# Transposing two of eight attention weight tiles on VectorE and through HBM in place of TensorE

**Profile.** The page is one execution under the profiler, slowest core; times in us unless marked ns, Lnnn a source line. Parts: engine busy times, 40 slices in busy tenths (PEclk is TensorE's granted clock), DMA queues, the critical chain, the costliest instruction groups (busy, mean ns, idle before and its releaser), DMA issues.

```text
span 402.1 us, 6805 instructions
## 1 busy us (share of the span) xinstructions
PE 384.7 (96%) x2237; PEld 316.9 (79%) x2237; DVE 287.2 (71%) x555; ACT 242.4 (60%) x446; POOL 207.7 (52%) x151
## 2 busy tenths in 40 slices
PE   4969999999999999999999999999999999989996
PEld 2547688888888888888888888888888766679996
DVE  3769788869895989598868968885977434206564
ACT  1468667747774777566765756774776247464440
POOL 0076737825781587267636744682575131057560
PEclk9999999999999999999999999999999999999999
DMA  4910230010001001000100010001001335026786
GB/s 112 360 57 2 92 145 0 2 52 0 0 10 42 0 0 52 0 0 0 52 0 0 0 52 0 0 0 54 2 0 27 104 91 115 2 52 158 198 220 210
DMA packets 7647, 22.76 MB, mean 57 GB/s; under 512 B 1808, under 2 KB 2576, under 8 KB 7408
## 3 DMA queue, kind: packets, MB, share of 16 engines
q0 software_dynamic: 1952, 9.13, 9.7%
q1 hardware_dynamic: 4384, 12.77, 8.9%
q10 hardware_dynamic: 1296, 0.66, 0.6%
HBM read 14.17 MB, written 4.19 MB: 46 GB/s over the span
## 4 chain that ended last, share of the span: by engine, by line
PE 75%; DVE 9%; ACT 8%; issue 5%; DMA 1%; POOL 1%; DVEq 0%; ACTq 0%
PE PS L400 58%; PE PS L480 9%; PE PS L538 5%; ACT E L877 3%; PE PS L525 2%; DVE ETL L1176 2%; DVE NMX L1161 1%; ACT ETH L886 1%; DVE XTF L1125 1%; DVE HNL L1188 1%; DMA MISC<-in_misc 1%; ACT HNH L860 1%; DVE T L1198 1%; DVE GS L1094 0%; ACT E L908 0%
## 5 line engine op out<-in xcount | busy, mean ns | idle before, releaser
L1476 POOL TENSOR_TENSOR E<-E,RI 128x1024 f32<-128x1024 f32 x64 | 124.7, 1948 | 104.6 <-DVE RI L1166 104.6
L877 ACT ACTIVATE E<-PS,NMX 128x1024 f32<-128x1024 f32 x64 | 71.5, 1118 | 43.4 <-DVE NMX L1161 43.3
L886 ACT ACTIVATE ETH<-PS 128x512 fp32r<-128x512 f32 x128 | 69.6, 597 | 35.3 <-PE PS L480 34.9
L1161 DVE TENSOR_REDUCE NMX<-PS 128x1 f32<-128x1024 f32 x64 | 77.9, 1217 | 14.6 <-PE PS L400 14.5
L1176 DVE TENSOR_TENSOR ETL<-PS,ETH 128x512 fp32r<-128x512 f32 x128 | 82.0, 682 | 4.6 <-ACT ETH L886 3.8
L480 PE MATMUL PS<-MISC,E 128*128 128x128 f32 x512 | 67.4, 274 | 3.7 <-POOL E L1476 2.7
L480 PEld LDWEIGHTS PS<-MISC,E 128*128 128x128 f32 x512 | 58.7, 140 | 15.0 <-POOL E L1476 5.9
L400 PE MATMUL PS<-ETH,VH 128*128 128x512 f32 x128 | 54.2, 423 | 0.2 <-DVE ETL L1176 0.2
L400 PE MATMUL PS<-ETH,VL 128*128 128x512 f32 x128 | 50.3, 393 | 0.0
L400 PE MATMUL PS<-ETL,VH 128*128 128x512 f32 x128 | 50.0, 391 | 0.0
L400 PE MATMUL PS<-KH,QH 128*128 128x512 f32 x128 | 41.5, 405 | 1.7 <-ACT E L877 1.2
(11 more groups left out here) (187 smaller groups left out, 705.8 us busy)
## 6 DMA issues: line engine op xcount, KB each, us to landing
XTF<-in_xt SPq DMA_DIRECT2D x8, 512.0 KB, 3.3
GX<-X POOLq DMA_DIRECT2D x8, 512.0 KB, 4.6
X<-in_x SPq DMA_DIRECT2D x7, 512.0 KB, 8.0
out<-X SPq DMA_DIRECT2D x7, 512.0 KB, 4.7
ETH<-in_synh POOLq DMA_DIRECT2D x1, 1024.0 KB, 5.1
ETH<-in_gam POOLq DMA_DIRECT2D x1, 900.4 KB, 9.2
ANH<-in_anah POOLq DMA_DIRECT2D x1, 896.0 KB, 5.1
ANL<-in_anal POOLq DMA_DIRECT2D x1, 896.0 KB, 6.8
```

Source lines behind the costliest of these rows:

```text
L877: act.activation(E[:, (t % 4) * N:(t % 4 + 1) * N], s_bank(t), ACT.Exp, bias=NMX[:, t % 2:t % 2 + 1], accum_out=RS[:, t % 4:t % 4 + 1]).th ...
L886: act.activation(et[:, h, 4 * k:4 * k + 4, i * P:(i + 1) * P], bank(ET_BANK + k).rearrange("p (j n) -> p j n", j=4), ACT.Copy).then_inc(s[ ...
L1161: dve.tensor_reduce(NMX[:, t % 2:t % 2 + 1], s_bank(t), AX.X, ALU.max, negate=True)\
L1476: TT(e, e, RI[:, t % 4:t % 4 + 1].broadcast_to([P, N]), ALU.mult)\
```

**Starting point.**

| | before |
|---|---|
| time, median of 3 runs | 403.53 us |
| span of the profiled execution | 402.1 us |
| TensorE matmul busy | 384.7 us (96%) |
| VectorE busy | 287.2 us (71%) |
| ScalarE busy | 242.4 us (60%) |
| GpSimd busy | 207.7 us (52%) |
| VectorE busy in 168 to 204 us, inside the loop | 30.42 of 36.00 us |
| TensorE's share of the chain that ended last | 75% |

**Task.**

```python
hn = group_norm(x) * norm_w + norm_b           # 16 groups
q, k, v = (conv1x1(hn, w, b).reshape(b, c, n) for w, b in ...)   # n = 1024
att = jnp.einsum('bci,bcj->bij', q, k) * c ** (-0.5)
att = jax.nn.softmax(att, axis=2)
out = jnp.einsum('bcj,bij->bci', v, att).reshape(b, c, h, w)
x = x + _conv1x1(out, wp, bp)
...
# then: fft2, a 7x7 kernel from a small MLP, a convolution of the spectrum, a 1x1 mix, ifft2, + x
```

**Change tried.** Tiles 4 and 5 of each image are no longer turned by TensorE. VectorE transposes each 32x32 block of them, which leaves every block in its group of 32 partitions, and writes the blocks into a buffer BLOCKS (`turn_blocks`). The Sync engine's queue writes BLOCKS to a scratch tensor in HBM with four transfers (`blocks_away`), and one transfer reads it back into the part of ETL that belongs to the pair (`blocks_back`), 1 MB each way. ScalarE copies the high part to ETH (`pair_hi`) and VectorE subtracts in place (`pair_lo`), both in slot 0 of the next image. ETL is stored in runs of 32 columns, so `et_lo` writes it and `values` reads it with that stride. E has three buffers for the exponentials and two for BLOCKS, where it had four in all.

```diff
@@ -220,7 +220,7 @@
         VH, VL = sb("VH", [P, TILES, P], F32R), sb("VL", [P, TILES, P], F32R)
-        E = sb("E", [P, 4 * N])
+        E = sb("E", [P, 5 * N])
         ETH = sb("ETH", [P, 2 * TILES * HALF], F32R)
@@ -262,6 +262,31 @@
+        def e_tile(t):
+            n = (0, 1, 2, 0, 1, 2, 0, 1)[t]
+            return E[:, n * N:(n + 1) * N]
+        BLOCKS = E[:, 3 * N:5 * N]
+        BY_BLOCKS, BY_TENSOR = (4, 5), (0, 1, 2, 3, 6, 7)
+        TURNS = len(BY_TENSOR)
+        def turn(b, t):
+            return TURNS * b + BY_TENSOR.index(t)
+        def etl_rows(h):
+            return ETL[:, h * TILES * HALF:(h + 1) * TILES * HALF]\
+                .rearrange("p (s j n) -> p s j n", s=16, j=TILES)
+        PAIR = slice(TILES * HALF, TILES * HALF + 2 * N)
+        pair_raw = ETL[:, PAIR].bitcast(F32).rearrange("p (s j n) -> p s j n", s=8, j=TILES)
+        def pair_eth():
+            return ETH[:, TILES * HALF:2 * TILES * HALF].rearrange("p (j m) -> p j m", j=TILES)\
+                [:, :, 0:2 * P].rearrange("p j (s n) -> p s j n", n=32)
@@ -296,7 +321,7 @@
             return nc.alloc_sbuf_tensor_at(name, shape, F32, offset=base + 4 * column)
-        A_XTF, A_HNH, A_HNL, A_QH, A_E, A_ETL = 0, N, 2 * N, 3 * N, 9 * N, 21 * N
+        A_XTF, A_HNH, A_HNL, A_QH, A_E, A_ETL = 0, N, 2 * N, 3 * N, 9 * N, 22 * N
         SYF = late("SYF", [P, F_END], A_XTF)
@@ -321,9 +346,12 @@
             p_gx a_gx p_rt a_rt p_r3 a_r3 p_v3 a_v3 v_gf p_vt a_vth v_vtl
+            v_tb d_away d_et a_hp v_lp
             a_kbh p_kh a_kh2 g_kx p_z v_o""".split()
...
+        away = nc.dram_tensor("away", (4, 32, 2, 4, 2 * P), F32)
@@ -375,10 +403,31 @@
+            def blocks_away():
+                for a in range(4):
+                    sp.dma_start(away[:, :, :, a].rearrange("g j i n -> j i g n"),
+                                 BLOCKS[32 * a:32 * a + 32, :]
+                                 .rearrange("p (i g n) -> p i g n", i=2, g=4))\
+                        .then_inc(s["d_away"], 16)
+            def blocks_back():
+                sp.dma_start(ETL[:, PAIR].bitcast(F32),
+                             away[:].rearrange("g j i a n -> (g j) (i a n)")).then_inc(s["d_et"], 16)
+            sp.wait_ge(s["v_tb"], 2)
+            blocks_away()
+            sp.wait_ge(s["d_away"], 64)
+            blocks_back()
             with sp.Fori(1, B) as b:
...
                     .then_inc(s["d_xt"], 16)
+                sp.wait_ge(s["v_tb"], 2 * b + 2)
+                blocks_away()
+                sp.wait_ge(s["d_away"], 64 * b + 64)
+                blocks_back()
             sp.wait_ge(s["g_vl"], 2 * B)
@@ -474,28 +523,33 @@
-                        pe.wait_ge(s["v_lo"], 2 * (TILES * b + t) + k - 1)
+                        pe.wait_ge(s["v_lo"], 2 * turn(b, t) + k - 1)
                     for j in range(4):
-                        c0 = (t % 4) * N + (4 * k + j) * P
+                        c0 = (4 * k + j) * P
                         ins = pe.transpose(bank(ET_BANK + k)[:, j * P:(j + 1) * P],
-                                           E[:, c0:c0 + P], eye)
+                                           e_tile(t)[:, c0:c0 + P], eye)
                     ins.then_inc(s["p_tr"], 1)
...
                 if c == 0:
-                    pe.wait_ge(s["v_lo"], 16 * b + 8 * h + 8)
+                    pe.wait_ge(s["v_lo"], 2 * TURNS * b + (8, 2 * TURNS)[h])
+                    if h == 1:
+                        pe.wait_ge(s["v_lp"], b + 1)
                     if pv == PV_BANK and (is_later(b) or h > 0):
...
                     pe.wait_ge(s["g_vl"], 2 * b + 2)
+                o = bank(pv).rearrange("p (s n) -> p s n", n=32)
                 for j in (2 * c, 2 * c + 1):
                     e0 = (h * TILES + j) * HALF
-                    for n, (a, r) in enumerate(passes(VH[:, j, :], VL[:, j, :],
-                                                      ETH[:, e0:e0 + HALF], ETL[:, e0:e0 + HALF])):
-                        ins = mm(bank(pv), a, r, j == 0 and n == 0, j == TILES - 1 and n == 2)
+                    for n, (a, r) in enumerate(passes(
+                            VH[:, j, :], VL[:, j, :],
+                            ETH[:, e0:e0 + HALF].rearrange("p (s n) -> p s n", n=32),
+                            etl_rows(h)[:, :, j])):
+                        ins = mm(o, a, r, j == 0 and n == 0, j == TILES - 1 and n == 2)
                 if c == 3:
@@ -546,7 +600,7 @@
                 features(0, bank(MISC_BANK))
-                pe.wait_ge(s["v_lo"], 2 * (TILES * b + 6) + 1)
+                pe.wait_ge(s["v_lo"], 2 * turn(b, 6) + 1)
                 features(1, bank(ET_BANK))
@@ -660,7 +714,7 @@
                         scores(b, t)
-                        if t >= 2:
+                        if t - 2 in BY_TENSOR:
                             transposes(b, t - 2)
@@ -874,7 +928,11 @@
                 act.wait_ge(s["v_mx"], TILES * b + t + 1)
-                act.activation(E[:, (t % 4) * N:(t % 4 + 1) * N], s_bank(t), ACT.Exp,
+                if t == 2 and is_later(b):
+                    act.wait_ge(s["v_tb"], 2 * b)
+                if t == 7:
+                    act.wait_ge(s["v_tb"], 2 * b + 1)
+                act.activation(e_tile(t), s_bank(t), ACT.Exp,
                                bias=NMX[:, t % 2:t % 2 + 1],
@@ -882,10 +940,14 @@
                 for k in range(2):
-                    act.wait_ge(s["p_tr"], 2 * (TILES * b + t) + k + 1)
+                    act.wait_ge(s["p_tr"], 2 * turn(b, t) + k + 1)
                     act.activation(et[:, h, 4 * k:4 * k + 4, i * P:(i + 1) * P],
...
+            def pair_hi(p):
+                act.wait_ge(s["d_et"], 16 * p + 16)
+                act.activation(pair_eth(), pair_raw, ACT.Copy).then_inc(s["a_hp"], 1)
@@ -961,8 +1023,10 @@
                         misc_hi(XTH[:, 0:4, :], "p_xt", 2 * p + 1, "a_xh")
-                    if cur and t >= 2:
+                    if cur and t - 2 in BY_TENSOR:
                         et_hi(b, t - 2)
+                    if prev and t == 0:
+                        pair_hi(p)
                     if prev and t == 1:
@@ -1168,13 +1232,30 @@
                 h, i = t // 4, t % 4
-                etl, eth = (e[:, :].rearrange("p (h j n) -> p h j n", h=2, j=TILES)
-                            for e in (ETL, ETH))
+                eth = ETH[:, :].rearrange("p (h j n) -> p h j n", h=2, j=TILES)
                 for k in range(2):
-                    dve.wait_ge(s["a_hi"], 2 * (TILES * b + t) + k + 1)
-                    part = (slice(None), h, slice(4 * k, 4 * k + 4), slice(i * P, (i + 1) * P))
-                    TT(etl[part], bank(ET_BANK + k).rearrange("p (j n) -> p j n", j=4),
-                       eth[part].bitcast(F32), ALU.subtract).then_inc(s["v_lo"], 1)
+                    dve.wait_ge(s["a_hi"], 2 * turn(b, t) + k + 1)
+                    j_ = slice(4 * k, 4 * k + 4)
+                    TT(etl_rows(h)[:, 4 * i:4 * i + 4, j_].rearrange("p s j n -> p j s n"),
+                       bank(ET_BANK + k).rearrange("p (j s n) -> p j s n", j=4, n=32),
+                       eth[:, h, j_, i * P:(i + 1) * P].bitcast(F32)
+                       .rearrange("p j (s n) -> p j s n", n=32), ALU.subtract)\
+                        .then_inc(s["v_lo"], 1)
+            def turn_blocks(b, t):
+                i = BY_BLOCKS.index(t)
+                dve.wait_ge(s["g_scl"], TILES * b + t + 1)
+                if i == 0 and is_later(b):
+                    dve.wait_ge(s["d_et"], 16 * b)
+                dve.transpose(BLOCKS[:, i * N:(i + 1) * N]
+                              .rearrange("p (g j n) -> p j g n", g=4, j=TILES),
+                              e_tile(t).rearrange("p (j g n) -> p j g n", g=4, j=TILES))\
+                    .then_inc(s["v_tb"], 1)
+            def pair_lo(p):
+                dve.wait_ge(s["a_hp"], p + 1)
+                TT(ETL[:, PAIR].rearrange("p (s j n) -> p s j n", s=8, j=TILES), pair_raw,
+                   pair_eth().bitcast(F32), ALU.subtract).then_inc(s["v_lp"], 1)
@@ -1258,8 +1339,12 @@
                         et_lo(p, 7)
-                    if cur and t >= 2:
+                    if prev and t == 0:
+                        pair_lo(p)
+                    if cur and t - 2 in BY_TENSOR:
                         et_lo(b, t - 2)
+                    if cur and t == 6:
+                        turn_blocks(b, 5)
                     if nxt and t == 2:
@@ -1269,6 +1354,8 @@
                         row_sum(b, t)
+                    if cur and t == 5:
+                        turn_blocks(b, 4)
                     if nxt and t == 2:
@@ -1472,7 +1559,7 @@
                 pool.wait_ge(s["v_ri"], TILES * b + t + 1)
-                e = E[:, (t % 4) * N:(t % 4 + 1) * N]
+                e = e_tile(t)
                 TT(e, e, RI[:, t % 4:t % 4 + 1].broadcast_to([P, N]), ALU.mult)\
```

**Forecast.** The prediction took a ring of TensorE then VectorE to bound each image: 1.4 to 1.7 us more over six images, about 9 us, plus 2 us behind the last image, less 2 us in the first; 412 us, range 402 to 422.

**Effect.** Run time went up by 5.0%.

The changed kernel took 423.9 us (median of four runs, 423.32 to 424.17) against 403.69 us for the kernel before on the same chip: ratio 1.0497, 95% interval 1.0483 to 1.0512, 5.0% slower. The prediction was 412 us, range 402 to 422.

What follows compares the result with a forecast made beforehand.

Steps and rivals of the forecast that it cites:

- ring: One image: TensorE from the T transposes to the next first score tile, then VectorE from first row maximum to next T.
- The removed transposes lie beside the ring, where TensorE will wait instead: Last two tiles of an image: 128 transposes, 16.9 us in all, go where TensorE already waits 0.31 us for T.
- 3.4 to 3.7 us more on VectorE, against idle time of 1.27, 0.42 and 0.31 us, so 1.4 to 1.7 us an image: VectorE's part of an image: added pair subtraction and turns, less one 1.28 us subtraction, exceed idle time by 1.4 to 1.7 us.
- six images and about 9 us: Steady loop: 1.4 to 1.7 us more an image, over six images, about 9 us.
- In the loop the round trip fits under other work: 1 MB out and back, some 10 us, ends near 201 us, ahead of the exponential at 204.3 us.
- Behind the last image, 2 us: After the loop: with no scores to cover the round trip, it adds 2 us.
- The first image gives 2 us back: Start of the loop: the first image takes 2 us off the added time.
- 2 - 2 = 0: Ends of the loop: 2 us added behind the last image, 2 us given back by the first.

**Why the prediction was wrong.**

The prediction took an image as a ring of two parts: TensorE leads from the transposes of T (the residual sum) to the first score tile of the next image, and VectorE leads from the first row maximum to the next T. The prediction had the direction and the mechanism of the steady loop, and missed the size: 412 us with a range up to 422, against 423.9 us. What it missed lies at the two ends of the loop.

**The main cause.** The change took 16.3 us of work off TensorE at a place where TensorE then waited for VectorE, and put 38.2 us of passes on VectorE against 20.6 us taken off. These passes lengthen every image, by 1.36 us, and stand in the row of work that nothing covers at the two ends of the loop. Shown by runs: with the removed transposes put back on TensorE, unused, the kernel took 424.3 us, no more than without; with the pair's subtraction cut to 256 of 2048 columns it took 416.0 us, with the two block transposes cut to a quarter 413.4 us. The second cause is the way through HBM: without it the kernel took 417.05 us, 6.9 us less. With all three cuts it took 400.4 us, against 403.5 us before.

**The removed transposes lie beside the ring, where TensorE will wait instead**: right for the changed kernel. TensorE's waits for VectorE grew from 0.31 us to 1.46 and 1.34 us an image, and the transposes put back filled them again. In the kernel before, VectorE did not yet lead its part of the ring alone: in the 25.87 us from the first row maximum to the next T, TensorE's matmuls filled all of the time and VectorE was busy for 22.60 us. The added passes made VectorE the slower one. With all three cuts, which leave VectorE about its old work, the period was 37.47 us against 38.08, so removing the 2.0 us of transposes an image was worth 0.6 us at most there, if nothing else in that kernel cost time. "VectorE: DVE Perf Modes" of the Trainium skill, section "Rules for kernel authors", advises TensorE for a 128x128 transpose if PSUM will do as its destination, and VectorE for 32x32 blocks. The trace agrees for this kernel: eight transposes of a tile took TensorE about 0.9 us, in time it had to spare, while two tiles by blocks took two turns of 1.24 us, transfers out and back, a copy of 1.92 us and a subtraction of 2.28 us.

**3.4 to 3.7 us more on VectorE, against idle time of 1.27, 0.42 and 0.31 us, so 1.4 to 1.7 us an image**: close, and in part by luck, as two errors cancel. The period rose by 1.36 us, from 38.08 to 39.44, just under the low end. By their durations the passes came to 3.50 us more, as forecast, but neighbours on VectorE overlap by about 0.1 us, and its busy time rose by 3.07 us. Of that 1.72 us went into idle time, about the 1.27 + 0.42 us foreseen, which leaves 1.35 us. The 0.31 us should not have been subtracted: that was TensorE's wait for VectorE, which gives VectorE no room. The forecast of six images and about 9 us compares with 6.79 us for five and 1.26 us for the last, 8.05 us.

**In the loop the round trip fits under other work**: right. It took 11.6 us from the end of the second turn to the start of ScalarE's copy, where 10 were forecast, and the copy still ended 0.6 us before the row maximum for which the exponential waits. Without the round trip the period was 39.38 us.

**Behind the last image, 2 us**: this is the step that failed. It cost 5.26 us of waiting and 2.19 us of slow matmuls, 7.45 us. The prediction took the excess of the transfers alone. Behind the last image everything that depends on them stands in one row: the last two transfers 9.5 us to landing, the copy 1.92 us, the pair's subtraction and the subtraction of tile 7 behind it, 17.1 us from the last turn to the value product, of which other work of TensorE covered only 11.7 us. And the 5.43 us of idleness brought TensorE's granted clock from 1.00 to 0.50 (from 2.4 to 1.2 GHz) for the next 4.4 us. "TensorE: Matmul & The Clock Gate" of the Trainium skill, section "HAM oscillation — how this bites in real kernels", describes this: a wait for transfers throttles the array, and the next work starts at half clock. The trace agrees: 0.50 here, and 1.00 behind the same place without the round trip, where TensorE waited 2.55 us.

**The first image gives 2 us back**: also failed. The prediction gave no reason for this term. Up to the second image's write of XTF in slot 6 the kernel lost 4.46 us, in two pieces.

The first piece is 0.96 us in image 0, which has no pair subtraction yet, but has the two block transposes. With these cut to a quarter the first XTF started at 39.79 us instead of 41.41, against 40.45 us before; in the runs that left them whole it started at 41.05 to 41.73 us. So the block transposes account for it.

The second piece is 3.50 us between the XTF writes of images 0 and 1, of which 1.36 us is what every image pays. Image 1 has no analysis of an earlier image ahead of its first scores, so ScalarE's copy, which waited 2.77 us for the transfers, ended behind the first row maximum, and the exponential and all behind it came late. Without the round trip this step was 1.94 us longer than before instead of 3.50. The 0.6 us beyond 1.36 that stay in it lie between image 0's XTF and image 1's first row maximum, 10.90 us against 10.24 before: TensorE, short of the removed transposes, waited 2.53 us for a tile scaled by GpSimd, and its granted clock over the next 4 us was 0.57. With the transposes put back it waited 0.78 us there, the clock stayed at 1.00, and the stretch took 10.25 us. In the changed kernel itself the same wait and low clock lie beside the longer wait for the transfers: with the transposes back, the step between the two XTF writes was as long, 38.96 against 38.92 us.

These two steps are 7.45 + 4.46 = 11.9 us where the sum had 2 - 2 = 0. With them, and 8 us for the steady loop, the sum is 20 us.

**What to carry to other kernels.**

A busy share of 96% on TensorE did not make it the engine to relieve. Look at what ends the wait right behind the removed work: where that is another engine, follow that engine through one whole period, and add up what the change puts on it and the idle time that can take it.

A chain of transfers and passes that hides under a steady loop must be summed once more where the loop begins and ends, from its start to its last consumer, every pass in its order on its engine, and against the work that is left there to cover it. An idle time of some microseconds on TensorE can cost again in the granted clock behind it, and work taken off TensorE can make such an idle time: here 2.52 us in image 0, followed by a clock of 0.57.

**What the runs showed of the hardware.**

VectorE transposed the 32x32 blocks of a 128x1024 f32 tile in 1243 ns, about the time of its row maximum over such a tile (1215 ns), and those of 128x256 in 445 ns. A subtraction over 128x2048 f32 from SBUF took 2284 ns, less than four of 512 columns from PSUM (4 x 680 ns). Four writes of 256 KB to HBM, issued within 3.3 us, had landed 6.7 us after the first issue, and reading 1 MB back took 4.8 us to landing. TensorE's granted clock after a wait of 5.43 us was 0.50; after one of 3.62 us, in the run with the short subtraction, it averaged 0.66 over 326 to 330 us; after one of 2.55 us, at the same place without the round trip, it stayed at 1.00. But after a wait of 2.52 us in image 0 it was 0.57 over the next 4 us, in the changed kernel and, after 2.53 us, without the round trip. So in this case the length of a wait alone did not tell whether the clock would fall.
